# Maxima five to a step, two norm columns beside x, and a split last step in a two-layer attention kernel

### Which function is being tuned?

```python
# layer 0: x (16, 56, 128), ctx (16, 1500, 96), 16 heads of 64
h = layernorm(x, ln1_g, ln1_b);  x = attention(h, h) @ sa_wo + sa_bo + x
h = layernorm(x, ln2_g, ln2_b);  x = attention(h, ctx) @ ca_wo + ca_bo + x
h = layernorm(x, ln3_g, ln3_b);  x = geglu(h) @ ff_w2 + ff_b2 + x
# layer 1: 16 heads of 8, causal self attention, then the second cross attention
h = layernorm(x, ln1_w, ln1_b);  x = x + self_attention(h) @ proj_w + proj_b
h = layernorm(x, ln2_w, ln2_b)
q, k, v = h @ q_w + q_b, ctx @ k_w + k_b, ctx @ v_w + v_b
attn = softmax(q k^T * scale)              # 56 queries x 1500 keys per head and batch
x = x + (attn v) @ out_w + out_b
h = layernorm(x, ln3_w, ln3_b);  x = x + gelu(h @ mlp1_w + mlp1_b) @ mlp2_w + mlp2_b
```

### What does the change do?

The norm's two columns ln1_g and ln1_b leave the column table and travel as columns 128 and 129 of x; the rest of the table moves from ScalarE's DMA queue to the sixth place of SyncE's, and the wait for it moves to the second norm. Part 1's pieces are laid out as slots of 3, 3, 2, 3, 2, 3, 2 in place of six threes: one slot ahead of step 0 as before, then five pieces in each of steps 0, 1 and 2 in place of 3, 6 and 6. One of step 0's three groups of two idle matmuls goes. The last exponential is cut in two (two chunks, then one), with value products of the last chunk waiting for the second alone. The last part's two output copies go to ScalarE and VectorE, one each, and two of the four idle matmuls behind the last values go.

```diff
--- before.py
+++ after.py
@@ -88,7 +88,7 @@
 PICK_BANKS = (1, 0)
 TURN_BANKS = (5, 5, 2, 4)
 
-COLS = [("L0_xattn_ln1_g", 1), ("L0_xattn_ln1_b", 1), ("L0_xattn_ln2_g", 1), ("L0_xattn_ln2_b", 1),
+COLS = [("L0_xattn_ln2_g", 1), ("L0_xattn_ln2_b", 1),
         ("L0_xattn_ln3_g", 1), ("L0_xattn_ln3_b", 1), ("L0_xattn_ff_b1", 2 * FB),
         ("L1_xattn_ln1_w", 1), ("L1_xattn_ln1_b", 1), ("L1_xattn_ln2_w", 1), ("L1_xattn_ln2_b", 1),
         ("L1_xattn_ln3_w", 1), ("L1_xattn_ln3_b", 1), ("L1_xattn_qkv_b", 3), ("q_b_rows", 2),
@@ -163,7 +163,8 @@
         ones = sb("ones", [128, 1])
         neg_half = sb("neg_half", [128, 1])
 
-        x, xb = sb("x", [128, D]), sb("xb", [128, D])
+        x_in, xb = sb("x_in", [128, D + 2]), sb("xb", [128, D])
+        x = x_in[:, 0:D]
         stats, mv = sb("stats", [128, 6]), sb("mv", [128, 2])
         var, rstd = sb("var", [128, 1]), sb("rstd", [128, 1])
         norm, hT = sb("norm", [128, D]), sb("hT", [D, 128])
@@ -256,11 +257,12 @@
 
 
         def load(sp):
-            sp.dma_start(x[:, :], a["x"]).then_inc(sem("x_in"), 16)
+            sp.dma_start(x_in[:, :], a["x"]).then_inc(sem("x_in"), 16)
             sp.dma_start(sa_wq[:, :], a["sa_wq"]).then_inc(sem("sa_wq_in"), 16)
             sp.dma_start(sa_wk[:, :], a["sa_wk"]).then_inc(sem("sa_wk_in"), 16)
             sp.dma_start(sa_wv[:, :], a["sa_wv"]).then_inc(sem("sa_wv_in"), 16)
             sp.dma_start(mask_k[:, :, :], a["mask_k"]).then_inc(sem("mask_k_in"), 16)
+            sp.dma_start(cols[:, :], a["cols"]).then_inc(sem("cols_in"), 16)
             sp.dma_start(ctxa[0][:, :, :], a["ctx"][0]).then_inc(sem("ctx0_in"), 16)
             sp.dma_start(sa_wo[:, :, :], a["sa_wo"]).then_inc(sem("sa_wo_in"), 16)
             sp.dma_start(rows[:, :, :], a["rows"].unsqueeze(0).broadcast_to([128, len(ROWS), D])
@@ -284,7 +286,6 @@
         def load_small(act):
 
             act.dma_start(ident[:, :], a["ident"]).then_inc(sem("ident_in"), 16)
-            act.dma_start(cols[:, :], a["cols"]).then_inc(sem("cols_in"), 16)
 
         LAYER1 = 16 * 5
 
@@ -310,7 +311,7 @@
                               ).then_inc(sem(n + ".norm"), 1)
             for b, k in meanwhile[1:]:
                 context_dve(dve, b, k)
-            if n == "ln0":
+            if n == "ln1":
                 dve.wait_ge(*upto("cols_in", 16))
             dve.wait_ge(*upto(n + ".T", 1))
             dve.tensor_scalar(hT[:, :], ps[:, bank, 0:128], g, b_, ALU.mult, ALU.add).then_inc(sem(n + ".hT"), 1)
@@ -629,9 +630,13 @@
             act.wait_ge(*upto("ca1.s", p + 1))
             if p >= 2:
                 act.wait_ge(*upto("ca1.pv", p - 1))
-            act.activation(pT_step[p % 2][:, 0:ROW_TILES * cols_].rearrange("p (k r x) -> p r k x", k=STEP_CHUNKS, r=ROW_TILES),
-                           ps[0:KP, SCORE_BANK:SCORE_BANK + ROW_TILES, 0:cols_].rearrange("p r (k x) -> p r k x", k=STEP_CHUNKS),
-                           ACT.Exp, scale=scale1).then_inc(sem("ca1.p"), 1)
+            to = pT_step[p % 2][:, 0:ROW_TILES * cols_].rearrange("p (k r x) -> p r k x", k=STEP_CHUNKS, r=ROW_TILES)
+            src = ps[0:KP, SCORE_BANK:SCORE_BANK + ROW_TILES, 0:cols_].rearrange("p r (k x) -> p r k x", k=STEP_CHUNKS)
+            if p < PARTS * STEPS - 1:
+                act.activation(to, src, ACT.Exp, scale=scale1).then_inc(sem("ca1.p"), 1)
+                return
+            act.activation(to[:, :, 0:2], src[:, :, 0:2], ACT.Exp, scale=scale1).then_inc(sem("ca1.p"), 1)
+            act.activation(to[:, :, 2], src[:, :, 2], ACT.Exp, scale=scale1).then_inc(sem("last_p"), 1)
 
         def high_act(act, g):
             act.wait_ge(*upto("ca0.p", g + 1))
@@ -686,6 +691,8 @@
                 return pT_step[n % 2][:, at:at + QT]
 
             for c in chunks:
+                if u == B and c == NC - 1:
+                    pe.wait_ge(*upto("last_p", 1))
                 for t in range(4):
                     if u < B:
                         mm = value_pe(pe, bank, t, 0, u, c, t, probs_of(c, t), c == 0, False)
@@ -711,10 +718,13 @@
                 act.copy(o_sb[:, 0:4, u, 0:S], ps[:, VALUE_SUMS[u], 0:2 * QT].rearrange("p (h s) -> p h s", s=S)
                          ).then_inc(sem("ca1.o"), 1)
                 return
-            act.wait_ge(*upto("o_zero", 1))
-            for b in range(B):
-                act.copy(o_sb[half(b), 4:6, b, 0:S], ps[half(b), VALUE_SUMS[u], 0:QT].rearrange("p (h s) -> p h s", s=S)
-                         ).then_inc(sem("ca1.o"), 1)
+            last_output(act, act.copy, 0, "ca1.o")
+
+        def last_output(eng, copy, b, signal):
+            eng.wait_ge(*upto("ca1.pv", PARTS * STEPS))
+            eng.wait_ge(*upto("o_zero", 1))
+            copy(o_sb[half(b), 4:6, b, 0:S], ps[half(b), VALUE_SUMS[B], 0:QT].rearrange("p (h s) -> p h s", s=S)
+                 ).then_inc(sem(signal), 1)
 
         def output_zeros_pool(pool):
 
@@ -746,7 +756,9 @@
 
         def pick_pe(pe, e):
 
-            pe.wait_ge(*upto("ca1.o", (2, 4)[e]))
+            pe.wait_ge(*upto("ca1.o", 2 + e))
+            if e == 1:
+                pe.wait_ge(*upto("last_o", 1))
             width = (GROUPS + 2, 2)[e] * (DH1 + 1)
             for r in range(2):
                 at = r * width
@@ -869,12 +881,10 @@
                 if p >= 1:
                     value_step_pe(pe, p - 1)
                 maxima1_slot_pe(pe, slots_at(p)[1])
-                if p == 0:
-                    keep_clock_pe(pe, VALUE_SUMS[0], PAIR_CLOCK)
                 if p == PICKS_AT:
                     pick_pe(pe, 0)
             value_step_pe(pe, PARTS * STEPS - 1)
-            keep_clock_pe(pe, 3, 4)
+            keep_clock_pe(pe, 3, 2)
             pick_pe(pe, 1)
             project_cross1_pe(pe)
 
@@ -936,6 +946,7 @@
                 if s == STEPS - 1 and u + 1 < PARTS:
                     shift1_dve(dve, u + 1)
             picked_dve(dve, 0)
+            last_output(dve, dve.tensor_copy, 1, "last_o")
             picked_dve(dve, 1)
             headsT1_dve(dve)
 
@@ -1052,8 +1063,8 @@
             pe.matmul(ps[0:QT, bank, 0:BLK], part(q_r, u)[half(j), pair * QT:(pair + 1) * QT],
                       k_r[half(j), u, k * BLK:(k + 1) * BLK], start=True, stop=True).then_inc(sem("ca1.piece"), 1)
 
-        SLOTS_AT = ((1, None), (2, 3), (4, 5), (None, None), (6, 7), (8, 9), (10, 11))
-        THREES = maxima(1, 1) // 3
+        SLOTS_AT = ((1, 2), (3, 4), (5, 6), (None, None), (7, 8), (9, 10), (11, 12))
+        SLOT_PIECES = ((), (3, 3, 2, 3, 2, 3, 2), (2,) * 6)
         MAXIMA_BANKS = ((), (0, 1, 7), (0, 1))
 
         def slots_at(p):
@@ -1061,9 +1072,9 @@
 
         def of_slot(slot):
 
-            u, n, first = (1, 3, 3 * slot) if slot < THREES else (2, 2, 2 * (slot - THREES))
-            for i in range(first, first + n):
-                yield u, i, MAXIMA_BANKS[u][i % n]
+            u, k = (1, slot) if slot < len(SLOT_PIECES[1]) else (2, slot - len(SLOT_PIECES[1]))
+            for i in range(sum(SLOT_PIECES[u][:k]), sum(SLOT_PIECES[u][:k + 1])):
+                yield u, i, MAXIMA_BANKS[u][i % len(MAXIMA_BANKS[u])]
 
         def maxima1_slot_pe(pe, slot):
 
@@ -1567,7 +1578,7 @@
         def _(dve):
             dve.memset(k_bd[:, :, :, :, :], 0.0).then_inc(sem("k_zero"), 1)
             dve.wait_ge(*upto("x_in", 16))
-            ln_dve(dve, "ln0", v(0, "ln1_g"), v(0, "ln1_b"))
+            ln_dve(dve, "ln0", x_in[:, D:D + 1], x_in[:, D + 1:D + 2])
             dve.wait_ge(*upto("k_zero", 1))
             for j, par in ((0, 0), (0, 1), (1, 0)):
                 k0_blocks(dve, dve.tensor_copy, j, par, "sa0.k_dve")
@@ -1768,7 +1779,8 @@
     for c in range(CORES):
         mine = slice(B * c, B * (c + 1))
         own = {
-            "x": np.concatenate([w("x")[mine], w("x")[mine, 2 * S - SLOT:S]], axis=1).reshape(B * SLOT, D),
+            "x": np.concatenate([np.concatenate([w("x")[mine], w("x")[mine, 2 * S - SLOT:S]], axis=1).reshape(B * SLOT, D),
+                                 w("L0_xattn_ln1_g")[:, None], w("L0_xattn_ln1_b")[:, None]], axis=1),
             "ctx": np.pad(np.concatenate([w("ctx_768")[mine], extra], axis=2).reshape(B, KP, NC, CA),
                           ((0, 0), (0, KPAD - KP), (0, 0), (0, 0))),
             "mask_s": w("mask_BxS_bf0")[mine],
```

### Where does the old version spend its time?

The page is one execution under the profiler, slowest core; times in us unless marked ns, Lnnn a source line. Parts: engine busy times, 40 slices in busy tenths (PEclk is TensorE's granted clock), DMA queues, the critical chain, the costliest instruction groups (busy, mean ns, idle before and its releaser), DMA issues.

```text
span 204.7 us, 4113 instructions; the slowest of 8 cores (202.1 to 204.7 us)
## 1 busy us (share of the span) xinstructions
PE 186.8 (91%) x1698; PEld 152.7 (75%) x1698; DVE 113.5 (55%) x216; ACT 113.7 (56%) x190; POOL 60.1 (29%) x78
## 2 busy tenths in 40 slices
PE   0498979989999999999999999999999999998894
PEld 0395968768888878888887799688676767776794
DVE  4128865978866747574223235734997894750031
ACT  2025655658778778578797466442313446555522
POOL 7701037896314422422256054121400000000010
PEclk9999999999999999999999999999999999999999
DMA  5999791000000000000000000000000000000000
GB/s 89 302 288 315 221 267 70 2 5 0 2 0 3 0 0 0 3 0 0 0 0 5 0 0 0 3 0 3 2 0 0 3 3 0 3 3 3 3 0 13
DMA packets 3458, 8.25 MB, mean 40 GB/s; under 512 B 784, under 2 KB 1296, under 8 KB 3440
## 3 DMA queue, kind: packets, MB, share of 16 engines
q1 hardware_dynamic: 3152, 7.91, 13.3%
q10 hardware_dynamic: 288, 0.08, 0.2%
HBM read 7.92 MB, written 0.07 MB: 39 GB/s over the span
## 4 chain that ended last, share of the span: by engine, by line
PE 78%; DVE 11%; ACT 4%; DMA 3%; issue 2%; POOL 1%; ACTq 0%; DVEq 0%; POOLq 0%
PE ps L1181 5%; PE ps L1052 5%; PE ps L615 5%; PE ps L608 5%; PE ps L662 5%; PE ps L664 4%; PE ps L609 4%; PE ps L663 4%; PE ps L527 3%; DMA cols<-in_cols 3%; PE ps L669 3%; PE ps L350 3%; PE ps L1252 3%; DVE pmax L547 3%; PE ps L294 3%; DVE pmax L1086 2%
## 5 line engine op out<-in xcount | busy, mean ns | idle before, releaser
L642 POOL TENSOR_TENSOR p_lo<-pT,p_hi 125x448 fp32r<-125x448 f32 x20 | 23.8, 1189 | 40.9 <-ACT p_hi L638 40.9
L623 ACT ACTIVATE pT<-ps 125x448 f32<-125x448 f32 x48 | 26.2, 545 | 13.5 <-PE ps L615 12.5
L632 ACT ACTIVATE pT<-ps 125x2016 f32<-125x2016 f32 (+1 forms) x12 | 20.0, 1665 | 19.4 <-PE ps L1181 19.4
L638 ACT CAST p_hi<-pT 125x448 fp32r<-125x448 f32 x48 | 27.3, 568 | 1.4
L554 DVE TENSOR_REDUCE pmax<-ps 128x1 f32<-128x500 f32 x30 | 19.9, 676 | 11.7 <-PE ps L527 11.7
L321 POOL TENSOR_TENSOR rstd<-var,neg_half 128x1 f32<-128x1 f32 x6 | 3.3, 556 | 75.2 <-DVE var L303 75.2
L642 DVE TENSOR_TENSOR p_lo<-pT,p_hi 125x448 fp32r<-125x448 f32 x28 | 18.4, 658 | 12.3 <-ACT p_hi L638 11.9
L1086 DVE TENSOR_REDUCE pmax<-ps 112x1 f32<-112x500 f32 x30 | 18.5, 672 | 5.4 <-PE ps L1052 5.3
L608 PE MATMUL ps<-q_lo,c_hi 96*125 96x448 f32 x48 | 18.2, 380 | 0.0
L662 PE MATMUL ps<-p_hi,cv_hi 125*97 125x448 f32 x48 | 17.7, 369 | 0.1
L615 PE MATMUL ps<-q_hi,c_hi 97*125 97x448 f32 x48 | 17.7, 369 | 0.0
(11 more groups left out here) (188 smaller groups left out, 363.1 us busy)
## 6 DMA issues: line engine op xcount, KB each, us to landing
ctxa<-in_ctx SPq DMA_DIRECT2D x2, 594.0 KB, 11.2
full<-in_full SPq DMA_DIRECT2D x1, 535.0 KB, 14.2
sa_wq<-in_sa_wq SPq DMA_DIRECT2D x1, 512.0 KB, 6.6
sa_wk<-in_sa_wk SPq DMA_DIRECT2D x1, 512.0 KB, 7.6
sa_wv<-in_sa_wv SPq DMA_DIRECT2D x1, 512.0 KB, 8.6
sa_wo<-in_sa_wo SPq DMA_DIRECT2D x1, 512.0 KB, 10.2
ca_wq<-in_ca_wq SPq DMA_DIRECT2D x1, 512.0 KB, 14.0
ca_wo<-in_ca_wo SPq DMA_DIRECT2D x1, 512.0 KB, 19.0
```

The costliest lines, as they stand in the source:

```text
L623: act.activation(pT[g % DEPTH], ps[0:KP, 2 + g % 3, 0:HS], ACT.Exp, scale=scale).then_inc(sem(n + ".p"), 1)
L638: act.copy(p_hi[g % DEPTH][:, :], pT[g % DEPTH][:, :]).then_inc(sem("ca0.ph"), 1)
L642: eng.tensor_tensor(p_lo[g % DEPTH][:, :], pT[g % DEPTH][:, :], p_hi[g % DEPTH][:, :].bitcast(F32), ALU.subtract).then_inc(sem("ca0" + sig ...
```

### What were the times without the change?

| what | us |
|---|---|
| time, median of 3 runs (range) | 206.58 (206.38 to 206.78) |
| the profiled execution's own time | 206.5 |
| its span, slowest core (all cores) | 204.7 (202.1 to 204.7) |
| TensorE busy | 186.8 (91%) |
| VectorE / ScalarE / GpSimd busy | 113.5 / 113.7 / 60.1 |
| the first projection's first matmul (L350) starts | 8.43 |
| one maximum of a block of part 1 or 2 (L1086), mean of 30 | 0.672 |
| one exponential of 125 x 448 (L623), mean of 48 | 0.545 |
| one exponential of 125 x 2016 in the timeline (L632) | 1.85 |
| the pick's last matmuls (L755 x4) start | 194.84 |

### Faster or slower?

The kernel now needs 1.2% less time.

| | before | after |
|---|---|---|
| time, median of the runs compared (us) | 206.66 | 204.43 |
| the profiled execution's own time (us) | 206.5 | 204.47 |
| its span, slowest core (us) | 204.7 | 202.7 |
| mean of the eight cores' spans (us) | 203.4 | 201.2 |

The ratio to the kernel before is 0.9881, with a 95% interval of 0.9851 to 0.9912: by the ratio the change takes off 2.5 us (1.8 to 3.1 us), by the medians 2.2 us. Executions that fell into a slower state of the chip (of the kernel after two of five, 220.52 and 225.64 us) are left out of every ratio but stand in some medians: without them 204.43 us would be 204.39 us, and of the experiments the start alone would have 205.34 us in place of 205.43 us and the end alone 205.92 us in place of 205.96 us.

What follows compares the result with a forecast made beforehand. Three stretches bound by different things (column table then sa_wq, VectorE's maxima, the end's exponential, copies and idle matmuls) add: 0.7 + 0.6 + 0.7 = 2.0 us, taken as 1.9 us: 204.7 us, range 203.9 to 205.7 us.

Steps and rivals of the forecast that it cites:

- cap: Start: first projection still needs sa_wq, landing near 7.76 us, against its start at 8.43 us; gain at most 0.7 us.
- The maxima: Second cross attention: five maxima in each of three steps bring the negation 0.7 us earlier; 0.6 us booked.
- The deduction for a later wait on TensorE: Second cross attention: 0.6 us booked of 0.7 us, as the shift then waits for value products on TensorE.
- The end: End of second cross attention: split exponential, copies side by side and two idle matmuls fewer give 0.7 us.
- its split: End: 0.3 us from the split exponential, 0.4 us from copies side by side and two idle matmuls fewer.
- the other side: Step 0 and last 11 us: fewer idle matmuls lower TensorE's clock, tail some 3 us longer, 207.8 us; slower 0.04.
- a wait behind: After the changed stretches: some of the 2.0 us may be lost to a wait, so 1.9 us was taken.
- the start's term: Start: hT follows the transpose without waiting for the column table, first projection then waits for sa_wq; 0.7 us.

Runs made afterwards that it cites:

- the start alone: Against the kernel before: norm's two columns beside x, column table sixth in SyncE's queue, nothing else; 205.43 us against 206.44 us, ratio 0.9947.
- the end alone: Against the kernel before: last exponential in two, last two output copies on two engines, two idle matmuls fewer; 205.96 us, ratio 0.9967.
- the maxima alone: Against the kernel before: pieces five to a step in steps 0 to 2, one of step 0's three idle groups left out; 205.91 us, ratio 0.9972.

### Why was the prediction right, and which term was too small?

**The main cause of the outcome is three savings that add: 0.8 to 1.1 us at the start, 0.66 us in the maxima of the second cross attention and 0.68 us at its end.** The start alone, the maxima alone and the end alone took 205.43, 205.91 and 205.96 us where the kernel before took 206.44 us beside them; their ratios take off 0.53%, 0.28% and 0.33%, together 1.14%, and the whole change takes off 1.19% (0.88% to 1.49%). The mean of the eight cores' spans, over all executions compared, says the same: 203.55 us before (23 executions), and 0.83, 0.70 and 0.83 us less with each part alone (5, 10 and 8 executions, standard errors near 0.1 us).

**The start: right mechanism, cap too low.** The prediction held that hT, the normed and transposed input, would come near 6.5 us (it came at 6.28 us), that the projection would then wait for sa_wq, its 512 KB of weights, and that this "caps the gain at 0.7 us". The step that missed took the landing of sa_wq as fixed. On the slowest core of the profiled execution the projection did start 0.73 us earlier, but that agreement is luck of the two cores: over three executions with the whole new start the latest core's projection started at 7.46 us on the mean, against 8.59 us in three with the old one, 1.1 us earlier. Two things were gained, and the means over eight cores tell them apart. With only the norm's columns moved beside x and the column table left in ScalarE's queue, sa_wq landed 5.95 and 5.97 us after its issue in two executions, as in the three with the old start (5.95, 5.97, 5.95); the projection started 0.1 to 0.2 us behind that landing and no longer 0.6 to 0.8 us behind it, and the first scores of the second cross attention came 0.43 us earlier (154.31 against 154.74 us). With the table moved behind mask_k in SyncE's queue as well, sa_wq landed after 5.42, 5.61 and 5.59 us, and the scores came another 0.39 us earlier (153.92 us). The sum is 0.82 us on the mean core. On the slowest core of an execution, which sets the time, those scores came at 154.88 us on the mean of three executions, against 156.09 us: 1.2 us. By the medians the start alone took off 1.0 us (by its ratio 0.7 to 1.5 us). What stays open is the second share. The start with the table left in its old queue took 205.54 us, with the table moved 205.43 us, which the intervals do not separate, and over all their executions the mean spans differ by 0.18 us with a standard error of 0.11 us. So the 0.39 us comes from five traced executions, and the times would fit half of it.

Where the table was in the other queue it landed 0.1 to 0.3 us behind sa_wq on 38 of the 40 cores of five executions (1.0 and 1.1 us on the other two), though it has 14.5 or 13.5 KB against 512 KB. The Trainium skill, "DMA: Bandwidth & Descriptors", section "Queues, rings and completion order", says that each DMA engine goes round between the queue rows it has work for, packet by packet. The trace agrees. Each of the two loads has 128 rows, of 4 KB and of 116 bytes, so turn by turn they would end together, as they did; and in the microsecond from 5 to 6 us, on the slowest core before, SyncE's queue (q1) and ScalarE's (q10) moved about as many packets (on the other seven cores 47 to 82 against 22 to 88). Queue, kind: packets, MB, share of 16 engines:

```profile
q1 hardware_dynamic: 69, 0.25, 91.7%
q10 hardware_dynamic: 70, 0.01, 5.4%
```

That these turns are what delays sa_wq, and by 0.4 us, is argued: the packets are not told apart by engine.

**The maxima: right, term by term.** Fifteen of the 18 reductions of part 1's maxima stand in steps 0 to 2 of the second cross attention, now five to a step. VectorE's six reductions to a step (3.60 us) were forecast as the bound of steps 1 and 2, with step 0 to grow a little and the negation to come 0.7 us earlier, of which 0.6 us was booked. Step 0 grew by 0.52 us (3.43 to 3.95 us), steps 1 and 2 shrank by about 0.6 us each (3.89 to 3.30 us), and the stretch of four steps fell from 14.56 to 13.90 us on every core. The deduction for a later wait on TensorE wasn't needed: the shift's products start 0.41 us behind the negation's start, before 0.42 us. What bounds steps 1 and 2 now is the round from the scores' start to the exponential's (1.20 us), the exponential (1.85 us) and 0.24 us to the next scores, 3.29 us in all, since the scores need the banks that the exponential reads. The prediction did not say how much each half of this part needs the other: with only the idle group taken out, the stretch took 14.23 us, with only the five-piece slots 14.53 us, where both together take 13.90 us. The third idle group then stands behind pieces that wait for VectorE and lengthens step 0 by 0.64 us (4.59 against 3.95 us), so the even slots are worth nothing (0.03 us) while it stands.

**The end: right, and so is its split.** The forecast was 0.3 us from the split exponential and 0.4 us from copies side by side and two idle matmuls fewer. The values ended 0.31 us earlier and the pick followed them 0.44 us sooner; behind the pick 0.08 us was lost, and on all cores 5.60 us fell to 4.91 us. The idle matmuls alone gave 0.19 us, for then the second copy held the pick; split and copies alone 0.33 us, for then the idle matmuls did; together 0.68 us. The durations for the pieces of the exponential were read right, 0.92 and 0.54 us, and the second starts 0.82 us behind the first, so the cut costs about 0.07 us (0.82 + 0.54 against 1.29). The Trainium skill, "ScalarE: Activation LUTs", section "What ACT_TABLE_LOAD costs", gives 186 ns plus 0.833 ns an element for an ACTIVATE with immediate scale and bias, and an overlap of about 93 ns back to back. The trace agrees within 0.02 us and shows an overlap of 0.10 us.

**The sum and the other side.** The terms added to 2.0 us, 0.1 us was taken off for a wait behind, and 204.7 us was named; 204.43 us was measured. What lies between them is the 0.1 us taken off and the start's term, 0.7 us for 0.8 to 1.1 us. No such wait came: from the norm to the end it takes 7.35 us, before 7.32 us. The way to a slower time was a lower clock for want of idle matmuls; it stayed at 1.00 in step 0 (155 to 158 us) and in the last 12 us, and is 1.00 on the mean of every core. (The 207.8 us named for that case is 0.1 us more than 204.7 us and 3 us; nothing hangs on it.)

### What carries over to other kernels?

Where a wait is released by a small load, look at what is released next and also at whether the small load runs beside the large one that then bounds: the landing of the large one may move too. When work is moved in TensorE's queue, look at what the idle matmuls then stand behind, and take them out if it is a wait that keeps TensorE long enough: here the moved maxima alone gave 0.03 us, the idle group's removal alone 0.33 us, and both together 0.66 us. In a program of eight independent cores, read a start from all cores, as the latest core sets the time.

### What did the runs show of the hardware that was not expected?

- In five executions with the column table (14.5 or 13.5 KB, 128 short rows) in ScalarE's queue, sa_wq landed 5.95 to 5.97 us after its issue on the mean of the cores; in three with the table in SyncE's queue behind it, after 5.42 to 5.61 us. The means agree this well though single cores range from 4.6 to 7.0 us.
- With 128 rows each, 14.5 KB in one queue and 512 KB in the other end together: the small load landed 0.1 to 0.3 us behind the large one on 38 of 40 cores.
- The stretch of four attention steps repeats to 0.02 us over cores and executions of a kernel (13.89 to 13.91 us in all sixteen cores with the even slots and no third idle group), so a local change of 0.03 us is visible in a trace. A single time cannot show it: 23 executions of the kernel before took 205.88 to 207.09 us.
